# A relational graph layer: half of the gathered tiles as one-pass products, a ring of 48 tiles, and a shorter first part of the gather list

**Profiler page.** The page is one execution under the profiler, slowest core; times in us unless marked ns, Lnnn a source line. Parts: engine busy times, 40 slices in busy tenths (PEclk is TensorE's granted clock), DMA queues, the critical chain, the costliest instruction groups (busy, mean ns, idle before and its releaser), DMA issues. The chain is left out here.

```text
span 1524.5 us, 19896 instructions
## 1 busy us (share of the span) xinstructions
PE 1406.5 (92%) x5533; PEld 787.4 (52%) x5540; DVE 1037.5 (68%) x2020; ACT 610.4 (40%) x1506; POOL 829.7 (54%) x1004
## 2 busy tenths in 40 slices
PE   5897789979999999998889899899999989999997
PEld 3674225656666666667346456344344444444443
DVE  8767997538888988887555732599833438994344
ACT  2346875346777777774510111453000036310000
POOL 3877760338777777771000024346777715576774
PEclk9999999989999999999989999899999989999999
DMA  7000000035444444447600030238987723797786
GB/s 275 25 26 28 27 26 18 7 100 133 119 126 123 126 125 121 127 117 140 248 0 0 0 139 28 90 137 313 353 279 211 208 64 115 249 343 225 210 264 179
DMA packets 141181, 207.58 MB, mean 136 GB/s; under 512 B 72768, under 2 KB 74304, under 8 KB 141120
## 3 DMA queue, kind: packets, MB, share of 16 engines
q0 software_dynamic: 40352, 123.02, 27.2%
q1 hardware_dynamic: 100448, 83.73, 17.4%
q10 hardware_dynamic: 320, 0.07, 0.0%
HBM read 147.83 MB, written 58.93 MB: 136 GB/s over the span
## 5 line engine op out<-in xcount | busy, mean ns | idle before, releaser
L1754 DVE SCALAR_TENSOR_TENSOR counts_by_dst<-ps,comp,counts_by_dst 128x512 f32<-128x512 f32 x336 | 222.3, 744 | 32.8 <-ACT counts_by_src L1800 31.2
L1841 PE MATMUL ps<-basis,h_cols 128*128 128x512 f32 x512 | 224.0, 601 | 1.5 <-PEq L1297 1.5
L1194 ACT ACTIVATE hot_y<-hot,slot 128x128 f32<-128x128 f32 x600 | 182.6, 388 | 0.1
L1091 POOL DMA_INDIRECT h_cols<-up_table,nodes x150 | 145.4, 970 | 43.5 <-issue 21.6
L1256 PEld LDWEIGHTS ps<-hot_y,msg 128*128 128x128 f32 x1200 | 157.7, 197 | 21.2 <-issue 1.4
L1841 PEld LDWEIGHTS ps<-basis,h_cols 128*128 128x128 f32 x512 | 98.7, 193 | 125.1 <-issue 120.4
L1256 PE MATMUL ps<-hot_y,msg 128*128 128x128 f32 x1200 | 160.2, 277 | 0.0
L1142 DVE TENSOR_TENSOR counts_by_dst<-counts_by_dst,ps 128x1024 f32 x76 | 92.8, 1221 | 45.0 <-PE ps L1258 44.4
L1258 PE MATMUL ps<-hot_y,msg 128*128 128x384 f32 x300 | 122.4, 490 | 0.0
L1709 POOL DMA_INDIRECT counts_by_src<-rel_table,list_rows x96 | 91.1, 949 | 52.7 <-issue 24.7
L1099 POOL TENSOR_TENSOR vector_y<-h_cols,slot 128x768 f32<-128x768 f32 x75 | 110.9, 1479 | 3.1 <-DMA h_cols<-up_table,nodes 1.6
(11 more groups left out here) (345 smaller groups left out, 2685.2 us busy)
## 6 DMA issues: line engine op xcount, KB each, us to landing
rel_table<-counts_by_dst SPq DMA_DIRECT2D x16, 1024.0 KB, 5.9
rel_table<-counts_by_dst SPq DMA_DIRECT2D x8, 1280.0 KB, 6.4
rel_table<-weights SPq DMA_DIRECT2D x4, 2048.0 KB, 14.0
basis<-in_L_gnn_basis SPq DMA_DIRECT2D x8, 1024.0 KB, 11.4
rel_table<-counts_by_dst SPq DMA_DIRECT2D x8, 768.0 KB, 3.5
edge_slots<-zeros SPq DMA_DIRECT2D x10, 512.0 KB, 4.7
hidden<-edge_slots SPq DMA_DIRECT2D x76, 64.0 KB, 2.3
weights<-in_L_gnn_W SPq DMA_DIRECT2D x4, 1024.0 KB, 11.1
```

The costliest lines, as they stand in the source:

```text
L1091: pool.indirect_dma_start(out=G[:, r, q, :], out_offset=None, in_=v.up_table, in_offset=bass.IndirectOffsetOnAxis(ap=nodes[r][:, q:q + 1], ...
L1194: last = act.activation(hot_y[b][:, q, m, :], hot[r][:, q, :], ACT.Copy, scale=slot[r][:, q, 4 + m:5 + m])
L1754: dve.scalar_tensor_tensor(row, ps[:, 4 * (t % 2) + b, :], comp[:, layer, k:k + 1], row, ALU.mult, ALU.add).then_inc(dve_mix, 1)
L1841: last = pe.matmul(ps[:, 4 * (t % 2) + b, :], hT[:, k, t * P:(t + 1) * P], basis[:, b, k, :], start=(k == 0), stop=(k == KT - 1))
```

**Starting point.**

| | before |
| --- | --- |
| median of 3 runs | 1523.07 us |
| profiled execution, its own time | 1526.26 us |
| its span | 1524.5 us |
| granted TensorE clock, mean of the span | 0.972 |
| TensorE busy with products | 1406.5 us (92%) |
| VectorE busy | 1037.5 us (68%) |
| GpSimd busy | 829.7 us (54%) |
| ScalarE busy | 610.4 us (40%) |

**Task.**

```python
src = concatenate([s, d, arange(1024)]); dst = concatenate([d, s, arange(1024)])   # s, d uniform, sorted by dst

def rel_graph_conv(h, src, dst, etypes, norm, basis, comp, bias, loop_w, apply_relu):
    hb = einsum('nd,bdo->bno', h, basis)              # 4 bases
    coef = comp[etypes]                               # 8 relations
    m = coef[:, 0, None] * hb[0][src]
    for b in range(1, 4):
        m = m + coef[:, b, None] * hb[b][src]
    m = m * norm[:, None]
    agg = segment_sum(m, dst, num_segments=1024)
    out = agg + bias + h @ loop_w
    return relu(out) if apply_relu else out
```

**Modification.** The second tile of each pair is no longer multiplied by a scaled one-hot in float32. ScalarE multiplies its gathered rows by the edge weights into a float32r tile (the high part), VectorE forms the rest (rows times weight minus the high part) as another, and TensorE multiplies both by a plain one-hot in float32r, one pass each. The tiles of these parts take the room of the table's stage, where late gathered tiles lay, so the ring is 24 pairs (48 tiles) in place of 32. The first part of the list holds sources of three row tiles in place of four, and GpSimd helps with the mix of three tiles in place of four; the thresholds of the early groups are kept for each of the two table semaphores.

```diff
+LOW_TILES = 3
...
-            dve.tensor_scalar(half_i[:], src_i[:], 9, None, ALU.arith_shift_right).then_inc(index_step, 1)
+            dve.tensor_copy(group_f[:], src_i[:]).then_inc(index_step, 1)
...
-            dve.tensor_copy(group_f[:], half_i[:]).then_inc(index_step, 1)
+            dve.tensor_scalar(group_f[:], group_f[:], float(LOW_TILES * P), None, ALU.is_ge).then_inc(index_step, 1)
...
-            for t in range(BINS // 2, BINS):
+            for t in range(LOW_TILES, BINS):
...
-                step(dve.tensor_scalar(code_f[:, 0:v.PAIRS], code_f[:, 0:v.PAIRS], 64.0, 64.0, ALU.mult, ALU.add))
-                step(dve.tensor_copy(v.list_need[:], code_f[:, 0:v.PAIRS]))
+                for b in range(2):
+                    low_at = 32 * len(range(b, LOW_TILES, 2))
+                    step(dve.tensor_scalar(low, code_f[:, 0:v.PAIRS], float(32 * (BINS // 2) - low_at), float(low_at), ALU.mult, ALU.add))
+                    step(dve.tensor_copy(v.list_need[:, b, :], low))
...
     EARLY = 24
-    RING = EARLY + 8
-    SHARED = BINS // 2
+    RING = EARLY
+    SPLITS = HOTS // 2
+    SHARED = LOW_TILES
...
+    split_room = v.by_dst_exact[:].rearrange("p a n -> p (a n)").rearrange("p (g d) -> p g d", d=D)
+    high = [split_room[:, 2 * n, :] for n in range(SPLITS)]
+    low = [split_room[:, 2 * n + 1, :] for n in range(SPLITS)]
...
-                need = pool.value_load(v.list_need[0:1, pair + 3:pair + 4], min_val=64, max_val=128)
+                needs = [pool.value_load(v.list_need[0:1, b, pair + 3:pair + 4], min_val=32, max_val=128) for b in range(2)]
                 for b in range(2):
-                    pool.wait_ge(table_out[b], need)
+                    pool.wait_ge(table_out[b], needs[b])
...
+        def one_hots(pair):
+            n, slot = 2 * pair, pair % SPLITS
+
+            dve.wait_ge(tile_summed, n + 1)
+            dve.tensor_scalar(hot[slot], v.iota1[:], v.list_hot[:, n, 0:1], v.list_hot[:, n, 1:2], ALU.is_equal, ALU.mult).then_inc(hot_set, 1)
+            dve.wait_ge(tile_summed, n + 2)
+            dve.tensor_scalar(hot_exact[slot], v.iota1[:], v.list_hot[:, n + 1, 0:1], None, ALU.is_equal).then_inc(hot_set, 1)
+
+        one_hots(0)
+        for pair in range(PAIRS):
+            if pair + 1 < PAIRS:
+                one_hots(pair + 1)
+            n, slot = 2 * pair + 1, pair % SPLITS
+            dve.wait_ge(high_set, pair + 1)
+            dve.scalar_tensor_tensor(low[slot], gathered(pair, 1), v.list_hot[:, n, 1:2], high[slot].bitcast(F32),
+                                     ALU.mult, ALU.subtract).then_inc(low_set, 1)
...
+        for b in range(2):
+            act.wait_ge(table_out[b], 32 * BINS // 2)
+        for pair in range(PAIRS):
+            n, slot = 2 * pair + 1, pair % SPLITS
+            act.wait_ge(rows_in[pair % RING], 32 * (pair // RING) + 32)
+            act.wait_ge(tile_summed, n + 1)
+            act.activation(high[slot], gathered(pair, 1), ACT.Copy, scale=v.list_hot[:, n, 1:2]).then_inc(high_set, 1)
...
-            for q in range(2):
-                n = 2 * pair + q
-                pe.wait_ge(hot_set, n + 1)
-                pe.matmul(ps[:, bass.ds(at, 1), :], hot[n % HOTS], gathered(pair, q),
-                          start=False, stop=False, skip_group_check=True).then_inc(tile_summed, 1)
+            n, slot = 2 * pair, pair % SPLITS
+            out_ = ps[:, bass.ds(at, 1), :]
+            pe.wait_ge(hot_set, n + 1)
+            pe.matmul(out_, hot[slot], gathered(pair, 0), start=False, stop=False, skip_group_check=True).then_inc(tile_summed, 1)
+            pe.wait_ge(hot_set, n + 2)
+            pe.wait_ge(low_set, pair + 1)
+            pe.matmul(out_, hot_exact[slot], high[slot], start=False, stop=False, skip_group_check=True)
+            pe.matmul(out_, hot_exact[slot], low[slot], start=False, stop=False, skip_group_check=True).then_inc(tile_summed, 1)
```

More of the change, by code:

```diff
@@ L164, in build_program @@
         v.list_words = sb("list_words", [P, v.WORDS], I32)
-        v.list_need = sb("list_need", [P, PAIRS], I32)
+        v.list_need = sb("list_need", [P, 2, PAIRS], I32)
         v.list_rows = sb("list_rows", [P, TILES], I32)
@@ L221, in front_block @@
         ps = v.ps
-        dst_i, src_i, type_i, bin_i, half_i, pos_i, tile_i = (sb(n, [P, COLS], I32) for n in ("dst_i", "src_i", "type_i", "bin_i", "half_i", "pos_i", "tile_i"))
+        dst_i, src_i, type_i, bin_i, pos_i, tile_i = (sb(n, [P, COLS], I32) for n in ("dst_i", "src_i", "type_i", "bin_i", "pos_i", "tile_i"))
         weight, dst_f, bin_f, group_f, pos, tile_f, lane_f, code = (sb(n, [P, COLS]) for n in ("weight", "dst_f", "bin_f", "group_f", "pos", "tile_f", "lane_f", "code"))
@@ L1289, in cheb_block @@
     z, BINS, KT, N, D = v.z, v.BINS, v.KT, v.N, v.D
-    LIST_STEPS = 39
+    LIST_STEPS = 41
     LIST_SET = 4
@@ L1350, in _ @@
             load_relational(sp, a, v, 0)
-            sp.wait_ge(table_set, 16 * BINS // 2)
+            sp.wait_ge(table_set, 16 * (BINS - LOW_TILES))
             for t in range(BINS):
@@ L1617, in relational_layer @@
     EARLY = 24
-    RING = EARLY + 8
-    HOT_STEPS = TILES // HOTS
-    assert 0 < TILES - HOT_STEPS * HOTS and EARLY % 4 == 0 and PAIRS <= v.WORD * v.WORDS
-    SHARED = BINS // 2
+    RING = EARLY
+    SPLITS = HOTS // 2
+    assert EARLY % 4 == 0 and PAIRS <= v.WORD * v.WORDS
+    SHARED = LOW_TILES
     POOL_RELS = 2
@@ L1643, in relational_layer @@
     terms = rows_room[:, 0:2 * POOL_TERMS, :].rearrange("p (b r k) d -> p b r k d", b=2, r=POOL_RELS)
[L1645 to L1652, removed]
+    places = ([rows_room[:, n, :] for n in range(16)] + [x[:, n, :] for n in range(BINS)]
+              + [more_room[:, n, :] for n in range(16)] + [h[:, n, :] for n in range(BINS)])
+    X_PLACE = 16
+    X_FREE = 4 * RING + X_PLACE + BINS
+    assert X_FREE <= TILES <= 6 * RING + X_PLACE and len(places) == 2 * RING
+    split_room = v.by_dst_exact[:].rearrange("p a n -> p (a n)").rearrange("p (g d) -> p g d", d=D)
+    high = [split_room[:, 2 * n, :] for n in range(SPLITS)]
+    low = [split_room[:, 2 * n + 1, :] for n in range(SPLITS)]
     def gathered(pair, q):
@@ L1657, in relational_layer @@
     table_rows = table.rearrange("(r t p) d -> t p r d", r=RELS, p=P)
-    old_weights = [v.w4[:, k * P:(k + 1) * P] for k in range(KT)] + [v.wo[:, k // 2, k % 2, :] for k in range(4)] + [v.up[:, k, :] for k in range(2)]
-    hot = [sb(f"hot{r}", [P, P])[:] for r in range(HOTS - len(old_weights))] + old_weights
+    hot = [sb(f"hot{r}", [P, P])[:] for r in range(SPLITS - 2)] + [v.up[:, k, :] for k in range(2)]
+    hot_exact = [v.w4_exact[:, k * P:(k + 1) * P] for k in range(KT)] + [v.wo_exact[:, k // 2, k % 2, :] for k in range(SPLITS - KT)]
     rows_in = [sem(f"rows_in{r}") for r in range(RING)]
@@ L1662, in relational_layer @@
     (turned, kept, based, act_term, dve_mix, pool_mix, hot_set, tile_summed,
-     row_step, out_done, bias_added, table_seen, x_back) = (sem(n) for n in (
+     row_step, out_done, bias_added, table_seen, x_back, high_set, low_set) = (sem(n) for n in (
          "turned", "kept", "based", "act_term", "dve_mix", "pool_mix",
-         "hot_set", "tile_summed", "row_step", "out_done", "bias_added", "table_seen", "x_back"))
+         "hot_set", "tile_summed", "row_step", "out_done", "bias_added", "table_seen", "x_back", "high_set", "low_set"))
     blk = c.enter_context(nc.Block())
```

**Effect.** Change in run time: +2.8%.

The changed kernel takes 1566.4 us (median of 4 runs, 1565.45 to 1568.23) where the kernel before takes 1523.28 us: 1.0277 times as long, with a 95% interval of 1.0256 to 1.0299. It is 43 us slower.

A forecast was written before the change was run, and what follows sets the result against it. GpSimd's gathers, no longer TensorE, were to bound each relational layer: second layer 1379.1 + 2 + 109 x 1.257 + 4.0 + about 2.3 gives 1524.4 against 1515.2 us, 18 later for two layers; forecast 1539 us, range 1525 to 1550.

The forecast's parts named there:

- TensorE faster, but GpSimd's 2.51 us a pair sets the end: Summing of gathered tiles: TensorE's pair falls from 1.72 us to at most 1.64, perhaps 1.3; GpSimd's 2.51 us bounds it.
- 20 pairs pass early and 110 gathers wait, not 102: Early gathers: 21 or 22 low pairs likely, the check by fours passes 20, so 110 gathers wait for the whole table.
- The table comes 2 us later, less a little for undisturbed writes: Mixed table: tile 3 has 24 mixes on VectorE, 2 us later; table writes that no gather disturbs give a little back.
- 109 x 1.257 us from the whole table to the last gather: GpSimd's gathers behind the whole table: 109 intervals at the earlier kernel's 1.257 us between gather starts.
- 4.0 us of landing, then about 2.3 us for the last pair: Layer's end: last gather lands in 4.0 us; scaling, subtraction and two products of the last pair take about 2.3 us.
- The strongest way to the other side: 24 low pairs leave 102 gathers; each layer ends about 1 us earlier, 1521 us; faster had chance 0.10.

**Why the prediction was right in its direction and wrong in its size.**

Forecast was 1539 us in a range of 1525 to 1550, from eight more gathers behind the table in each layer; measured were 1566.4 us. The main cause of the outcome is that in both relational layers of the changed kernel the gathers on GpSimd set the end, and the change lengthens their stream behind the whole table by 18 us a layer, while what it takes from TensorE is no longer on the path. Two parts make it up. The shorter first part of the list costs 21.6 us alone, put into the kernel before (1545.6 us), and 16.0 us inside the change (1550.4 us with four row tiles again). VectorE's subtraction costs 20.7 us: with the low part left out and the high part multiplied twice the changed kernel takes 1545.7 us. Some 16 us of that are longer gathers, and 4 us lie at the end of the second layer, where VectorE's bias additions now stand behind the last subtraction. With both taken back, what is left of the change stands at 1527.6 us, 3.5 us over the kernel before.

The sum forecast 18 us for the two layers; the two traces are 38 us apart. Of the 20 us between them the slower pace of the gathers is 16, the end of the layers (from the last gather's start) is 7, and a table that came sooner than forecast takes 3 off. The pace is the step that failed; no term of the sum stood for what the subtraction does to a gather.

**TensorE faster, but GpSimd's 2.51 us a pair sets the end.** Right. Where gathered tiles stand ready, the changed kernel's TensorE starts a pair every 1.32 us, where it took 1.72 us. With the copies, the three products and the ring kept, and both costs gone, the kernel gains nothing (1527.6 us). In the whole change TensorE was busy 25 us less and the time went up.

**20 pairs pass early and 110 gathers wait, not 102.** Right, in both layers. Counted from the reference's edge list, two of the eight bins hold only two pairs whose sources all lie in the first three tiles, and the other six hold three: 22 pairs, of which the check by fours lets 20 through. With four tiles there are 29, and all 24 early pairs pass. GpSimd idles 27.5 us in the second layer, from the 40th early gather to the whole table. The first gathers do start earlier, 62.5 us after the layer's first transpose and not 76.9, and it brings nothing.

**The table comes 2 us later, less a little for undisturbed writes.** Both effects are there, but the second is not little: in the second layer the last write is issued 134.8 us after the first transpose, not 133.4, and the first gather behind it starts 4.9 us after the issue, not 6.7. So the gathers behind the table start 0.4 us sooner in this layer, and 1.7 us later in the first (137.8 us after its first basis product, not 136.1).

**109 x 1.257 us from the whole table to the last gather: this step failed.** The time from the first gather behind the whole table to the last was forecast as the number of gathers times the pace of the kernel before. There VectorE ran one-hots of 128x128 beside the gathers, and only at the end of the second layer eight bias additions. The subtraction, which reads two tensors of 128x512 from SBUF, now stands beside them 75 times a layer. Measured were 144.9 us and not 137.0 us; without the subtraction it was 137.1 us. So 7.9 us a layer were missed. The trace of the kernel before held a sign of it: one gather took 1.23 us in place of 0.95 us, when it began while a bias addition ran, which also reads two tensors of 128x512 from SBUF. It ended 0.82 us after the addition, as the long gathers of the changed kernel end 0.82 us after the subtraction. The Trainium skill says in "SBUF — State Buffer", section "Who interferes with whom", that a VectorE instruction with two SBUF inputs contends with a GpSimd instruction that reads SBUF, and that one with at most one does not, outside the two-port modes. The traces here agree in both halves. The first half is these long gathers. For the second, in the kernel before 48 early gathers a layer took 0.95 us on the average beside VectorE's mixes, which are as large (128x512) but read one of their two inputs from PSUM.

**4.0 us of landing, then about 2.3 us for the last pair: mis-sized.** In the second layer of the changed kernel it is 5.3 us of landing, 1.5 us for copy and subtraction, and then 4.8 us of bias additions. The forecast looked at the data that the last pair needs, and not at the order of VectorE's program, where these additions stand behind the loop in which the last subtraction now is. From the last gather to the end are 21.1 us, against 18.4 us before. The landing was too small too: the median of 4.0 us is that of all gathers, and the last one of the second layer took 5.6 us in the kernel before and 5.3 to 6.0 us in the five others. Hence GpSimd was only 1.1 us from setting the end of a layer in the kernel before, and not 3.4 us, and the shorter first part alone cost 10.8 us a layer on the average instead of the 6.6 expected of it.

**The strongest way to the other side** was 24 pairs in the first part, 1521 us. With four row tiles, which give these 24 pairs, the changed kernel takes 1550.4 us: it would have been slower in that case too, by the slower gathers, by the additions, and by some 3.5 us a layer that the 25th pair waits for the first pair's split in the ring of 24 (without the subtraction the second layer shows 1.1 us of this).

**What to carry to other kernels.**

Before an engine on the path is made faster, ask how far behind the next one is, measured to the end of the chain (last issue, its own landing time, last use): here it was 1.1 us a layer, so a faster TensorE could win next to nothing. A gate that lets work through in groups is worth what falls below it after rounding: count the groups that will really pass before the share is lowered, as a share that is just a whole number of groups on the average misses one in some bins, here in two of eight. And an instruction that moves to an engine beside GpSimd's gathers is to be priced with what it does to them, and by where it stands in its engine's program: what comes behind it in order waits with it.

**What the runs showed of the hardware.**

An indirect gather of GpSimd took 0.95 us beside VectorE instructions that read one input from PSUM, and up to 1.60 us when a VectorE instruction of 0.75 us with two SBUF inputs ran at its start. It then ended 0.82 us after that instruction did. Three of the 35 gathers of the changed kernel in that position kept 0.95 us all the same. One that began 0.07 us or more after the gather's start drew it out by at most 0.1 us. Two different instructions with two SBUF inputs did so, the subtraction and the bias addition: in four of the kernels, the one before among them, the gather that began while the first or second of the eight additions ran took 1.00 to 1.30 us, and ended 0.82 us after that addition. The gathers behind it, which began within 0.01 us of the next addition's start, kept 0.95 us. That two inputs in SBUF are the reason was not tried by an edit that moves one input alone; it rests on these two instructions, and on the mixes with one input in PSUM, which left the gathers alone.

The last gather of the second layer landed later than most, 5.3 to 6.0 us after its start in all six kernels, where the median of each kernel's gathers is 3.9 to 4.1 us; so it is in kernels without the subtraction too. Nothing here shows why.
